# Three fp32r products for q, k and v, and two attention tiles merged before the last head group ends

### Which function is being tuned?

```python
h = concatenate([tokens(x), txt], axis=1)            # (4, 549, 192)
y = layernorm(h)
q, k, v = split_heads(y @ w_qkv + b_qkv)             # 192 -> 3 * 192
local = softmax(q @ k.T / 4) @ v
mem = split_heads(memory @ w_mem + b_mem)
out = local + softmax(q @ mem.T / 4) @ mem
h = h + out @ w_out + b_out
y = layernorm(h)
weights, sel = top_k(softmax(y @ router_w.T), 2)
h = h + sum(weights[j] * (gelu(y @ w1[sel[j]]) @ w2[sel[j]]) for j in (0, 1))
```

### Which lines change?

The normalised rows and w_qkv are held as a high part, rounded to fp32r by ScalarE, and a low part, the difference, made by VectorE (the new step "xlow", which runs behind ScalarE's copy and on whose end the products now wait). Each f32 product of q, k and v becomes three fp32r products: high by high, high by low, low by high. The low part of the weights is made once, in the first "xlow". In the merge of the last sequence the first two tiles move into the last head group, each behind the unit that ends its columns, and use the ring of three banks. The merge after the last unit has three tiles left, and the low parts of the late pieces of w2 ("whi" and "wlo") stand behind all of its steps, partly behind the first up product.

```diff
@@ -113,16 +114,16 @@
 ROOT_STEPS, TOP2_STEPS, SLOT_STEPS, TABLE_STEPS = 4, 4, 3, 4
 ROOT_GUESS = 0x5F3759DF
 
-WORK = {"xT": 0.3, "qk": 1.3, "v": 0.7, "split": 0.75, "stack": 0.5, "max": 0.8, "norm": 0.8, "attT": 0.3, "proj": 1.4,
+WORK = {"xT": 0.3, "xlow": 0.3, "qk": 1.3, "v": 0.7, "split": 0.75, "stack": 0.5, "max": 0.8, "norm": 0.8, "attT": 0.3, "proj": 1.4,
         "ln2": 0.3, "ln2T": 0.3, "router": 0.4, "top2": 0.8, "chances": 0.3, "rank": 1.0, "slot": 0.8, "tiles": 0.8, "scatter": 0.1,
         "root": 0.6, "whi": 2.0, "wload": 0.5}
 
 
 def plan():
 
-    front = lambda b: [("ln1", b * TT), ("ln1", b * TT + 1), ("xT", b * TT)] + [s for t in range(TT + 1) for s in (
+    front = lambda b: [("ln1", b * TT), ("ln1", b * TT + 1), ("xT", b * TT), ("xlow", b * TT)] + [s for t in range(TT + 1) for s in (
         ([("ln1", b * TT + t + 2)] if t + 2 < TT else []) +
-        ([("xT", b * TT + t + 1)] if t + 1 < TT else []) +
+        ([("xT", b * TT + t + 1), ("xlow", b * TT + t + 1)] if t + 1 < TT else []) +
         ([("qk", b * TT + t), ("v", b * TT + t)] + [("split", b * TT + t, x) for x in range(2)] if t < TT else []) +
         ([("stack", b * TT + t - 1, x) for x in range(2)] if 1 <= t else []))] + [("swap", b)]
     maxima = lambda g: [("max", g, t, j) for t in range(TT) for j in range(GH + 1 if t < TT - 1 else 3)] + [("negmax", g)]
@@ -177,6 +178,12 @@
         at(high, ("whi", k))
         for x in range(2):
             at(low + 0.9 * x, ("wlo", k, x))
+    for t in range(AHEAD):
+        i, x = NT - TT + t, 36.3 + 4.9 * t
+        at(x, ("norm", i, 0))
+        at(x + 0.3, ("norm", i, 1))
+        at(x + 2.0, ("attT", i))
+        at(x + 3.4, ("proj", i))
     fill += [(NG * units - 4, len(fill) + i, ("xload", i)) for i in range(2)]
     fill.sort()
 
@@ -199,17 +206,17 @@
     b, e = B - 1, B * TT - TT
     late = range(EARLY, len(CHUNKS))
     low = lambda k: [("wlo", k, x) for x in range(2)]
-    beside = [[("xT2", 0)], [], [], [], [("whi", late[0])] + low(late[0]), [("whi", late[1])] + low(late[1]),
-              [("up", 0), ("whi", late[2])] + low(late[2])]
-    for t in range(TT + 2):
+    for t in range(AHEAD, TT + 2):
         if t < TT:
             order += [("norm", e + t, l) for l in range(2)]
-        if 1 <= t <= TT:
+        if AHEAD + 1 <= t <= TT:
             order.append(("attT", e + t - 1))
-        if 2 <= t:
+        if AHEAD + 2 <= t:
             order.append(("proj", e + t - 2))
-        order += beside[t]
-    order += [("xT2", 1), ("whi", late[3])] + low(late[3]) + [("gelu", 0), ("hid", 0), ("high", 0), ("low", 0), ("up", 1), ("gelu", 1)]
+        if t == AHEAD:
+            order.append(("xT2", 0))
+    order += [("up", 0)] + [s for k in late[0:2] for s in [("whi", k)] + low(k)] + [("gelu", 0), ("hid", 0), ("high", 0), ("low", 0)]
+    order += [("whi", late[2])] + low(late[2]) + [("xT2", 1), ("whi", late[3])] + low(late[3]) + [("up", 1), ("gelu", 1)]
     order += [("root", b, x) for x in range(ROOT_STEPS)]
 
     rounds = [([("ln2", e + t)] if t < TT else []) + ([("ln2T", e + t - 1)] if 1 <= t <= TT else []) +
@@ -235,13 +242,13 @@
 
 
 ORDER = plan()
-JOBS = {"img": "D", "mem": "AA", "memT": "AA", "xT": "A", "qk": "A", "v": "A", "stack": "A", "max": "D",
+JOBS = {"img": "D", "mem": "AA", "memT": "AA", "xT": "L", "qk": "A", "v": "A", "stack": "A", "max": "D",
         "maxT": "A", "norm": "D", "attT": "A", "proj": "D", "ln2T": "A", "router": "D", "rank": "D"}
 
 
 def in_merge(s):
 
-    return s[0] in ("norm", "attT", "proj") and s[1] >= NT - TT
+    return s[0] in ("norm", "attT", "proj") and s[1] >= NT - TT + AHEAD
 
 
 def in_gate(s):
@@ -254,7 +261,7 @@
 
 def ring_plan():
 
-    place, drain, bank, after, last, count, nth = {}, {}, {}, {}, {}, {"A": 0, "D": 0}, [0, 0, 0]
+    place, drain, bank, after, last, count, nth = {}, {}, {}, {}, {}, {"A": 0, "D": 0, "L": 0}, [0, 0, 0]
     for s in [("mem",), ("img", 0), ("memT",)] + ORDER:
         for part, who in enumerate(JOBS.get(s[0], "")):
             key, which = s + (part,), 1 if in_merge(s) else 2 if in_gate(s) else 0
...
@@ -327,11 +336,17 @@
             tokw = esb("tokw", [P, PC, D])
             clsb = esb("clsb", [2, D])
             pos = esb("pos", [NIMG, D])
-            wmem = [esb("wmem_a", [P, D]), esb("wmem_b", [DL + 1, D])]
-            memT = [esb("memT_a", [P, MEM]), esb("memT_b", [DL + 1, MEM])]
-            koff = esb("koff", [KM - KQ, KEYS])
+            with ExitStack() as first:
+                fsb = lambda name, shape, dt=F32: first.enter_context(nc.sbuf_tensor(name, shape, dt))
+                wmem = [fsb("wmem_a", [P, D]), fsb("wmem_b", [DL + 1, D])]
+                memT = [fsb("memT_a", [P, MEM]), fsb("memT_b", [DL + 1, MEM])]
+                koff = fsb("koff", [KM - KQ, KEYS])
+            wqkv_high = [esb("wqkv_a_high", [P, 3 * D], F32R), esb("wqkv_b_high", [DL + 1, 3 * D], F32R)]
             koffb = esb("koffb", [KM - KQ, KEYS], BF16)
-            wqkv = [esb("wqkv_a", [P, 3 * D]), esb("wqkv_b", [DL + 1, 3 * D])]
+            with ExitStack() as first:
+                wqkv = [first.enter_context(nc.sbuf_tensor("wqkv_a", [P, 3 * D], F32)),
+                        first.enter_context(nc.sbuf_tensor("wqkv_b", [DL + 1, 3 * D], F32))]
+            wqkv_low = [esb("wqkv_a_low", [P, 3 * D], F32R), esb("wqkv_b_low", [DL + 1, 3 * D], F32R)]
 
 
             qst, kst, val = [[], []], [[], []], [None, None]
@@ -355,6 +370,8 @@
             mrow = esb("mrow", [MROW + 8, T], BF16)
             pr = esb("pr", [P, 3, 2, 2 * QC])
             stage = esb("stage", [P, 2, SW])
+            xT_low = [esb("xT_a_low", [P, 2, P], F32R), esb("xT_b_low", [DL, 2, P], F32R)]
+            xT_high.append(esb("xT_b_high", [DL + 1, 2, P], F32R))
         oT = [oT_even, oT_odd]
 
 
...
@@ -661,10 +679,10 @@
 
         @block.scalar
         def _(act):
-            def transposed(dst, key, buf, n):
+            def transposed(dst, key, buf, n, done):
                 job_done(act, key)
                 act.activation(dst[0][:, buf, 0:n], bank(key)[:, 0:n], ACT.Copy)
-                act.activation(dst[1][0:DL, buf, 0:n], bank(key)[0:DL, P:P + n], ACT.Copy).then_inc(s_dr["A"], 1)
+                act.activation(dst[1][0:DL, buf, 0:n], bank(key)[0:DL, P:P + n], ACT.Copy).then_inc(done, 1)
 
             def hidden_steps(act):
 
@@ -716,13 +734,17 @@
 
             for x in range(2):
                 transposed_parts(("memT", x), x, MEM, KEYS - MEM)
+            act.wait_ge(ld_qkv, 32)
+            act.wait_ge(s_koff, 1)
+            act.activation(wqkv_high[0][:], wqkv[0][:], ACT.Copy)
+            act.activation(wqkv_high[1][:], wqkv[1][:], ACT.Copy).then_inc(s_wqhigh, 1)
             gelu_of, high_of, result_of = hidden_steps(act)
             for s in ORDER:
                 kind = s[0]
                 if kind in ("xT", "attT", "ln2T"):
                     i = s[1]
                     n = rows_of(i % TT)
-                    transposed(xT, s + (0,), i % 2, n)
+                    transposed(*((xT_high, s + (0,), i % 2, n, s_xhigh) if kind == "xT" else (xT, s + (0,), i % 2, n, s_dr["A"])))
                     if kind == "ln2T":
 
                         if i >= TT:
@@ -908,7 +930,7 @@
 
             for x in range(2):
                 transpose_parts(("memT", x), x, 0, MEM)
-            pe.wait_ge(ld_qkv, 32)
+            pe.wait_ge(s_wqlow, 1)
             pe.wait_ge(ld_out, 64)
 
             for s in ORDER:
@@ -937,11 +959,13 @@
                     transpose2(bank(s + (0,)), xn[0:n, i, :], n).then_inc(s_ring, 1)
                 elif kind in ("qk", "v"):
                     drained(pe, ("xT", i, 0))
-                    lhs = (xT[0][:, i % 2, 0:n], xT[1][:, i % 2, 0:n])
                     c0, c1 = (0, 2 * D) if kind == "qk" else (2 * D, 3 * D)
                     job_free(pe, s + (0,))
                     group(bank(s + (0,))[0:n, 0:c1 - c0],
-                          [(lhs[k], wqkv[k][:, c0:c1]) for k in range(2)]).then_inc(s_ring, 1)
+                          [x for k, rows in enumerate((P, DL)) for x in (
+                              (xT_high[k][:, i % 2, 0:n], wqkv_high[k][:, c0:c1]),
+                              (xT_high[k][:, i % 2, 0:n], wqkv_low[k][:, c0:c1]),
+                              (xT_low[k][:, i % 2, 0:n], wqkv_high[k][0:rows, c0:c1]))]).then_inc(s_ring, 1)
                 elif kind == "stack":
                     pe.wait_ge(s_split, 2 * i + 2)
                     transpose_parts(s + (0,), s[2], i % 2, n)
@@ -1016,8 +1040,8 @@
                     ins.then_inc(s_value, 1)
                 elif kind == "norm":
                     l = s[2]
-                    if t == 0:
-                        pe.wait_ge(s_keep, (b + 1) * G * NC)
+                    if l == 0:
+                        pe.wait_ge(s_keep, ((b + 1) * G - 1) * NC + (t * P + n - 1) // QC + 1)
                     job_free(pe, s + (0,))
                     for g in range(G):
```

(23 more changed lines are left out.)

### What did one profiled run look like?

One profiled execution on the slowest core, in us unless ns is written; L12 is line 12 of the kernel. 1 busy time (PEld: TensorE's weight loads), 2 busy tenths in 40 slices (PEclk: granted clock), 3 DMA queues, 4 the chain that ended last, 5 costly groups with the idle time before them and its releaser, 6 DMA issues.

```text
span 702.4 us, 15101 instructions
## 1 busy us (share of the span) xinstructions
PE 615.6 (88%) x5177; PEld 422.4 (60%) x5178; DVE 460.2 (66%) x1160; ACT 344.9 (49%) x669; POOL 117.0 (17%) x103
## 2 busy tenths in 40 slices
PE   3777999989989988989988989886799999999991
PEld 1541444545545555545555555344689999999991
DVE  2559665657658777657878867938547765556551
ACT  2320256546564565564465665764345444444440
POOL 3000000000000002300002300600022753333332
PEclk9795599889999998998999975698899999999997
DMA  7038000630007500008303605433123543333321
GB/s 233 4 127 114 1 1 16 177 53 3 1 2 177 67 25 26 27 4 185 58 25 132 190 26 129 126 88 92 31 50 54 110 89 57 54 53 53 53 38 17
DMA packets 55512, 48.66 MB, mean 69 GB/s; under 512 B 18880, under 2 KB 51749, under 8 KB 55450
## 3 DMA queue, kind: packets, MB, share of 16 engines
q1 hardware_dynamic: 46512, 39.21, 23.5%
q0 software_dynamic: 8608, 7.56, 7.0%
q10 hardware_dynamic: 330, 1.07, 0.4%
HBM read 31.35 MB, written 16.11 MB: 68 GB/s over the span
## 4 chain that ended last, share of the span: by engine, by line
PE 44%; DVE 19%; DMA 18%; issue 8%; ACT 5%; SPq 4%; POOL 2%; DVEq 0%; POOLq 0%; ACTq 0%
DMA out<-yb,tag 15%; PE rings L818 10%; PE psO L1008 8%; PE psS L993 8%; PE rings L965 7%; DVE mx L1304 5%; PE psS L818 2%; SPq L560 2%; PE psO L878 2%; ACT mrow L759 1%; PE rings L1023 1%; DVE mt L1306 1%; DVE stats L1101 1%; ACT pr L768 1%; PE rings L823 1%
## 5 line engine op out<-in xcount | busy, mean ns | idle before, releaser
L768 ACT ACTIVATE pr<-psS 128x732 f32<-128x732 f32 x180 | 139.2, 780 | 100.4 <-PE psS L993 99.7
L1304 DVE TENSOR_REDUCE mx<-rings 128x1 f32<-128x512 f32 x192 | 128.1, 685 | 69.8 <-PE rings L965 66.3
L965 PE MATMUL rings<-kst,qst 96*128 96x512 bf16 (+1 forms) x480 | 113.4, 340 | 9.0 <-DMA kst<-parts_transposed 5.6
L652 POOL DMA_INDIRECT slots<-rows,slot x40 | 44.8, 1120 | 418.7 <-DVEq L1188 407.4
L1008 PE MATMUL psO<-pr,val 128*32 128x183 f32 x1440 | 101.7, 357 | 6.7 <-ACT oT_odd L776 4.0
L993 PE MATMUL psS<-qst,kst 100*128 100x183 bf16 x720 | 95.1, 263 | 2.4 <-DMA qst<-mrow 2.4
L639 POOL DMA_INDIRECT out<-yb,tag x42 | 65.5, 1560 | 157.6 <-DMA out<-yb,tag 80.4
L993 PEld LDWEIGHTS psS<-qst,kst 100*128 100x128 bf16 x720 | 55.1, 103 | 57.7 <-issue 47.6
L878 PE MATMUL psO<-w,hTh 128*128 x252 | 81.6, 373 | 1.4 <-DVE hTl L1243 1.3
L680 ACT ACTIVATE hTh<-rings 128x384 fp32r<-128x384 f32 x84 | 36.7, 489 | 72.3 <-PE rings L860 72.3
L965 PEld LDWEIGHTS rings<-kst,qst 96*128 96x128 bf16 (+1 forms) x480 | 38.6, 105 | 41.6 <-DVE mx L1304 13.1
(11 more groups left out here) (206 smaller groups left out, 1014.6 us busy)
## 6 DMA issues: line engine op xcount, KB each, us to landing
parts_transposed<-partsT SPq DMA_DIRECT2D x4, 1440.0 KB, 4.9
kst<-parts_transposed SPq DMA_DIRECT2D x72, 80.0 KB, 3.5
qst<-parts_transposed SPq DMA_DIRECT2D x72, 68.6 KB, 3.3
mx_in<-slots SPq DMA_DIRECT2D x42, 96.0 KB
w1a_raw<-in_w SPq DMA_DIRECT2D x4, 768.0 KB, 7.8
stage<-in_w SPq DMA_DIRECT2D x8, 384.0 KB, 9.0
w_raw<-in_w SPq DMA_DIRECT2D x4, 672.0 KB, 7.6
rows<-in_txt SPq DMA_DIRECT2D x4, 384.0 KB, 7.7
```

Source lines behind the costliest of these rows:

```text
L652: pool.indirect_dma_start(out=slots, out_offset=bass.IndirectOffsetOnAxis(ap=slot[0:n, b, c, t:t + 1], axis=0), in_=src, in_offset=None).t ...
L768: act.activation(pr[:, n % 3], psS[:, n % 2, :, 0:2 * QC], ACT.Exp, scale=HD ** -0.5).then_inc(s_exp, 1)
L965: ins = pe.matmul(bank(s + (0,))[r:r + n, c:c + k1 - k0], qst[sl][g % G][0:KQ, x, t * P:t * P + n], kst[sl][g % G][0:KQ, x, k0:k1], start= ...
L1304: ins = dve.tensor_reduce(mx[0:n, g % 2, t, j:j + 1], bank(s + (0,))[0:n, :], AX, ALU.max)
```

### How long did it take before?

| What | Value |
|---|---|
| median of 3 runs | 704.69 us (701.99 to 719.1) |
| profiled execution, its time and its span | 704.23 us, 702.4 us |
| busy: TensorE, VectorE, ScalarE, GpSimd | 615.6, 460.2, 344.9, 117.0 us |
| mean granted TensorE clock | 0.904 |
| 20 to 45 us (first projections): TensorE, VectorE, ScalarE busy | 22.14, 10.55, 11.47 us, clock 0.77 |
| 330 to 380 us (attention): the same | 46.56, 39.64, 28.27 us, clock 1.00 |
| 380 to 430 us (attention): the same | 45.31, 38.18, 29.92 us, clock 0.84 |
| 430 to 470 us (last head groups): the same | 34.12, 28.21, 28.98 us, clock 0.78 |
| 470 to 480 us (merge of the last sequence): the same | 7.55, 7.86, 1.87 us, clock 1.00 |
| 480 to 490 us (merge, first up product): the same | 5.54, 8.47, 6.59 us, clock 0.77 |
| 520 to 702 us (experts): the same | 167.78, 106.17, 80.05 us, clock 0.98 |

### What was predicted before the run?

It took TensorE to bound attention (busy 46 of every 50 us) and VectorE the stretch before the experts. Terms -6 +4 +1.5 -5 +3 -2.5 sum to -5 us: 699.7 us, 8 times in 10 within 690 to 708.

### What happened to the run time?

Run time went up by 4.0%.

The changed kernel takes 735.21 us, median of 10 runs (730.11 to 743.16), against 707.43 us for the kernel before in 10 runs (701.99 to 719.1). The ratio is 1.0399, with a 95% interval of 1.0356 to 1.0442: about 28 us slower. All ratios here compare fast executions with fast ones and therefore differ a little from the quotient of the medians beside them.

What follows compares the result with a forecast made beforehand.

Steps and rivals of the forecast that it cites:

- its largest term: Projections of q, k, v: six fp32r products save 0.3 us per tile, v nothing on average; 6 us off TensorE over 20 tiles.
- a term that was put at nothing: Steps of the projections: the prediction gives no cost for the new step moving the places of other steps.
- 4 us come back through later maxima: Attention: two added VectorE subtractions per tile, about 0.5 us, 10 us in all, give back 4 us through later maxima.
- VectorE would wait for ScalarE's copy: Attention: before the subtractions VectorE waits for ScalarE's copy, which runs between the exponentials; no separate size given.
- 1.5 us more at the start, for the low part of the weights: Before the first product: weight subtractions and the first tile's low part make the start about 1.5 us longer.
- Two tiles leave the merge behind the last attention unit, 5 us: Between attention and experts, where VectorE sets the end: two tiles of 2.5 us each leave, saving 5 us.
- low parts of w2 move behind the first up product of the experts, 2 to 3 us: Start of experts: low parts of w2, 1.4 us each, hide 3 us under the first up product; 2 to 3 us saved.
- The last head group pays 3 us for the two tiles: Last head group, TensorE nearly full: two tiles cost about 1.5 us of TensorE each, 3 us back, perhaps less.
- The strongest way to the other side: Attention: VectorE, held by ScalarE, passes 0.8 us per tile to TensorE; 16 us lost instead of 4, 712 us; no separate chance.

### Why the kernel became slower and the prediction missed

**The main cause.** TensorE runs at 1.2 GHz for longer, in the first projections and in attention. In the traces the kernel before had a mean granted clock of 0.904 over 702.4 us, the changed one 0.847 over 740.9 us, and the two products are 635 and 628 us. In all the eleven traces this product lies between 627 and 638 us, with spans from 701.6 to 740.9 us. Two things in the change move the clock. With the weight of the new step in the plan set to 0, so that the steps of the projections stand where they stood, the whole change fell from a ratio of 1.0399 to 1.0189; with f32 products for the first sequence on top, it fell to 1.0031 (0.9954 to 1.0109), which can't be told from the kernel before. So each costs about half of the 4%.

**The step of the prediction that failed** is its largest term, 6 us off TensorE for shorter products. It priced them at 2.4 GHz everywhere, took the clock as given, and took their rate from the middle of a long series. In the first projections they ran at 1.2 GHz and kept the clock there, 4.25 us per tile, and at 2.4 GHz they weren't shorter than the f32 products either, 1.44 us against 1.33 us for q and k. The second failure is a term that was put at nothing: what the new step does to the places of the other steps, which cost 2.1%.

**First, fp32r products in the first projections.** These run before attention. With f32 products the clock rises to 2.4 GHz at 28.0 us. With fp32r products it stays at 1.2 GHz until 60 us (in one of four traces with such products it rose for 3.4 us at 36 us and fell again), although TensorE is busy for 22.2 of the 25 us from 20 to 45 us; it rises at last behind 10 us of f32 products of the images. A tile's products take 4.25 us, where a tile's f32 products, with only the first sequence put back to f32, take 32.47 to 34.49, 2.0 us. The first maximum, the start of attention on VectorE, comes at 68.5 instead of 56.1 us. The fp32r products alone, with no other step moved, made the kernel 2.1% slower (720.9 us, ratio 1.0208). In the whole change with the old places, f32 products for the first sequence alone brought 723.9 down to 715.8 us, measured side by side. What stays open: the mean granted clock of the executions without a trace doesn't follow the loss as the traces do. In 10 of the 30 executions with fp32r products in the first projections, span times clock is 646 to 655 us, in all others at most 644 us. So in these ten, up to 20 us of the span aren't told by the mean clock. That fp32r products in the first projections cost the time is shown by the runs; that the lost time stands in the mean clock holds for the four traced ones.

The Trainium skill says in "TensorE: Matmul & The Clock Gate", What's actually happening, that the throttled state is the default and that activity releases it. The traces agree for f32 products, behind which the clock rose at 27.5 to 31.1 us. They don't agree for fp32r products, which kept TensorE as busy from 20 to 45 us (22.2 us against 22.1), one instruction of 384 columns every 0.32 us, and had the clock at 2.4 GHz before 59 us in one trace of four, for 3.4 us; the measurement decides here.

**Second, the moved places.** Half of the loss has nothing to do with what the new step computes. A fixed plan lays the steps of all engines out by their weights. The new step's weight of 0.3 moved 21 other steps by one place each, and both halves of a split (q and k cut into bf16 parts), 2 us of VectorE, came to stand together ahead of a maximum, which empties a bank that TensorE's next score product needs. That product then waits up to 2 us (7.7 us of such waits against 1.0 us), and the clock falls to 1.2 GHz for 10 us, as at 210.6 us, 1.5 us behind the end of such a wait. All waits of TensorE together hardly grew, 35.6 against 34.4 us, so what counts is where they stand and how long single ones are. That the wait makes the clock fall is read from their order in the traces; no run changed the wait alone. With f32 products and an empty step in the same places the kernel took 722.3 us (ratio 1.0241), and 724.0 us with the step's work in it. With the weight at 0, which leaves the projections in place, the whole change fell from a ratio of 1.0399 to 1.0189. In the traces the second third of each sequence's first head group takes 19.1 to 19.2 us instead of 14.7 us, 13.3 us over three sequences, and with the weight at 0 it is back at 14.5 to 14.8 us. With the moved places but f32 products it took 15.4 to 20.5 us, so these waits don't always take the clock down; which share of the loss falls in other stretches, the single traces don't settle. Another 17.7 us of the changed kernel's trace are two further falls, in stretches of the second and third sequence that took 29.5 us each instead of 20.6 and 20.7 us. Such falls come and go: the trace with the merge alone has one of them too, and that of the whole change with f32 products in the first sequence has neither.

**Point by point.**

- *TensorE saves 0.3 us per tile, 6 us in all.* Missed at full clock too. The six products of q and k take 200.03 to 201.47 with the clock at 2.4 GHz, 1.44 us, where 1.05 us was forecast and f32 took 1.33 us: the middle ones do follow every 0.17 us, but the first takes 0.28 us and the last starts 0.27 us behind its neighbour and holds TensorE for 0.37 us. Those of v take 1.0 us (202.42 to 203.42) against 0.75 us. The step that failed was to take the rate from the middle of a long series. And in the first projections the same products ran at half the clock. The Trainium skill, "FP8 and Floating Point Precision", TensorE Precision Notes, counts four passes for a true f32 product. The trace agrees: two instructions of 0.33 us for 384 columns, each twice the 0.17 us of one fp32r product. By these rows three products in place of four passes was all there was to gain.
- *4 us come back through later maxima.* This was the price of the new step on VectorE, two subtractions per tile that delay the maxima. The sign and the place were right, the size and the reason were not. By the ratios 2.1%, some 15 us, came back through steps that were moved. The added subtractions made no difference that shows (724.0 us with them, 722.3 us with the step empty). That VectorE would wait for ScalarE's copy cost it 1.0 us between 80 and 470 us.
- *1.5 us more at the start, for the low part of the weights.* Right: the first product starts at 23.31 us instead of 21.54 us.
- *Two tiles leave the merge behind the last attention unit, 5 us; low parts of w2 move behind the first up product of the experts, 2 to 3 us.* Half right. The first gelu comes 9.1 us sooner after the last output. But the low parts are then still to be made, TensorE waits 4.5 us for VectorE ahead of the second up product, and at the seventh gelu 4.9 us of it are left (55.0 against 59.9 us).
- *The last head group pays 3 us for the two tiles.* It paid 3.9 us in the changed kernel and 2.1 us with the merge alone. So by the traces the merge should bring 1 to 2 us. Measured alone it made the kernel 1.1% slower (713.7 us in 10 runs, ratio 1.0111, interval 1.0055 to 1.0167), and on top of the products it changed nothing that shows (ratios 1.0405 without it and 1.0399 with it). The trace of the kernel with the merge alone is of its fastest execution, 703.4 us, and doesn't show why; this stays open.
- *The strongest way to the other side, VectorE passing 0.8 us per tile on to TensorE, 712 us.* It named waits of TensorE for VectorE, which did come, and priced them by their own length. All waits for maxima grew by 5.0 us (12.7 against 7.7 us), and the moved places cost some 15 us. That the clock makes up the difference fits the stretches above.

### What carries over to other kernels?

Price a change on TensorE at both clock levels, and ask what it does to the clock: here a stretch of fp32r products stayed at 1.2 GHz where f32 products had raised it. Where one list orders the work of all engines, the weight that a new step is given is a change of its own: compare the order of the other steps before and after, and try the step once with the weight 0. Multiply span and mean granted clock of two traces before looking for lost work; here that product pointed at the clock at once. Look at more than one execution before resting on it: in a third of those with fp32r products in the first projections it came out some 20 us higher.

### What did the runs show of the hardware that was not expected?

- TensorE, with fp32r products and the transposes between them and no break of over 0.4 us from 23.4 to 50 us, stayed at 1.2 GHz in three traces; in a fourth it rose for 3.4 us at 36 us. With f32 products in their place it went to 2.4 GHz at 27.5 to 31.1 us in all seven traces.
- With the same instructions, the stretch between two copies of outputs in the third sequence took 10.10 us in the kernel before and 16.41 us in the kernel with the merge alone, while the stretches of 7.70 and 13.21 us behind it differed by 0.06 and 0.07 us. The clock fell there in 8 of the 11 traces, and with the stretch ahead of it one such fall costs 6 to 9 us. No kernel was traced twice, so that it changes from one execution to the next is an inference: the kernel before took 699.2 to 729.5 us over all its runs, with mean granted clocks from 0.916 to 0.867. Differences under 1% stayed unclear.
